# Turning activation tiles on TensorE instead of by DMA in an eight-core attention and feed-forward kernel

## The edit

Units 2 to 15 turn x1 and x3 on TensorE, into PSUM banks, and ScalarE evicts each tile; the DMA transposes go. The identity of the turns and the constant of the scores share one tile (`cb`), which SyncE reloads twice in a unit. The x of units 2 to 4 is kept from x1 to x3 rather than fetched again. Unit 1 sums the quarters of two weight pairs rather than three, unit 2 of three rather than two.

```diff
-PAIRS = {1: (1, 4, 7), 2: (2, 5), 3: (0, 3, 6)}
+PAIRS = {1: (2, 5), 2: (1, 4, 7), 3: (0, 3, 6)}
...
+        def x1_bank(a, j):
+            if a == 2:
+                return ta[j]
+            if a <= ST + 1:
+                return ta[3] if j % 2 else tf[1 if a <= ST else 3]
+            return ta[j % 3]
...
+                def x1_turn(a, j):                       # TensorE
+                    eng.wait_ge(a_x1, 4 * a + j + 1)
...
+                    else:
+                        eng.wait_ge(v_wo, 8 * (a - 1) + 8)
+                        if j == 3:
+                            eng.wait_ge(a_t1, turned(a, 0))
+                    for c in range(KC):
+                        ins = eng.transpose(
+                            x1_bank(a, j)[:, 128 * c:128 * c + 128], x1_slot(a, j)[:, 128 * c:128 * c + 128], eye[:])
+                    ins.then_inc(t_x1, 1)
...
                     sums_of(p, m, 2, pQ, sums[1])        # group(p, m), TensorE
+                    if p + 2 < units and m >= 6:
+                        x1_turn(p + 2, 2 * m - 12)
...
                     plain_half(p, m, 7, pf[1])
+                    if p + 2 < units and m >= 6:
+                        x1_turn(p + 2, 2 * m - 11)
...
+                    if p >= ST and p + 2 < units:        # downs(p), TensorE
+                        eng.wait_ge(a_t1, turned(p + 2, 3))
                     product(p, 0, 3, "Q", True)
...
                     product(p, 0, 7, "Q", False)
+                    if x3_late:
+                        x3_turn(a, 0)
                     eng.wait_ge(v_d, comb_no(p, 0, 2))
                     product(p, 0, 6, "X", False)
+                    if x3_late:
+                        x3_turn(a, 1)
                     eng.wait_ge(v_h, h_done(p))
                     product(p, 1, 4, "Q", True)
+                    if x3_late:
+                        x3_turn(a, 2)
...
                     product(p, 1, 5, "R", True)
+                    if x3_late:
+                        x3_turn(a, 3)
...
-                def x1_turn(a, j):                       # ScalarE
-                    eng.wait_ge(a_x1, 4 * a + j + 1)
+                def x1_evict(a, j):
+                    eng.wait_ge(t_x1, turned(a, j))
                     eng.wait_ge(t_v, 2 * a)
-                    eng.dma_start_transpose(out=xT_cols(xT1, j), in_=x1_slot(a, j)).then_inc(d_t1[j], 16)
+                    eng.activation(
+                        xT_cols(xT1, j), x1_bank(a, j)[:].rearrange("p (c s) -> p c s", s=128), AF.Copy).then_inc(a_t1, 1)
...
-                        if nxt and 3 <= m < 7:           # groups(p), ScalarE
-                            x1_turn(p + 2, m - 3)
+                        if nxt and m == 7:
+                            x1_evict(p + 2, 1)
                         silu_part(p, m, 4)
...
+                        if nxt and m == 6:
+                            x1_evict(p + 2, 0)
+                        if nxt and m == 7:
+                            x1_evict(p + 2, 2)
                         silu_part(p, m, 5)
+                        if nxt and m == 6:
+                            x1_apply(p + 2, 3)
+                        if nxt and m == 7:
+                            x1_evict(p + 2, 3)
...
                     r_copy(p, 0)                         # downs(p) from unit 4, ScalarE
-                    if more:
-                        x3_apply(a, int(p < ST))
                     c12_evict(p, 0)
                     if more:
-                        x3_turn(a, int(p < ST))
-                    if p >= ST:
-                        x3(a, 1)
+                        x3_apply(a, 0)
+                        x3_apply(a, 1)
                     c21_evict(p, 0)
-                    x3(a, 2)
-                    x3(a, 3)
+                    if more:
+                        x3_apply(a, 2)
+                        x3_apply(a, 3)
+                        x3_evict(a, 0)
+                        x3_evict(a, 1)
+                        x3_evict(a, 2)
                     r_copy(p, 1)
+                    if more:
+                        x3_evict(a, 3)
```

More of the change, by code:

```diff
@@ L121, in build_nc @@
         hx = E(nc.sbuf_tensor("hx", [128, 3 * HP * 128], BF16))
-        pf = [E(nc.psum_tensor(f"pf{i}", [128, 512], F32)) for i in range(2)]
         with contextlib.ExitStack() as pctx:
-            pf += [pctx.enter_context(nc.psum_tensor(f"pf{i}", [128, 512], F32)) for i in (2, 3)]
+            pf = [pctx.enter_context(nc.psum_tensor(f"pf{i}", [128, 512], F32)) for i in range(4)]
             pa = [pctx.enter_context(nc.psum_tensor(f"pa{i}", [128, 512], F32)) for i in range(4)]
         with contextlib.ExitStack() as pctx:
-            pt = [pctx.enter_context(nc.psum_tensor(f"pt{i}", [128, D], BF16)) for i in range(6)]
+            tf = [pctx.enter_context(nc.psum_tensor(f"tf{i}", [128, D], BF16)) for i in range(4)]
+            ta = [pctx.enter_context(nc.psum_tensor(f"ta{i}", [128, D], BF16)) for i in range(4)]
+        pt = tf[2:] + ta
         pX, pR, pQ = pf[2], pa[3], pf[3]
@@ L153, in build_nc @@
         d_id = sem("did")
+        d_eye = sem("deye")
+        d_ones = sem("dones")
         d_bo = sem("dbo")
-        d_t1 = [sem(f"dt1{j}") for j in range(4)]
-        d_t3 = [sem(f"dt3{j}") for j in range(4)]
+        t_x1 = sem("tx1")
+        t_x3 = sem("tx3")
+        a_t1 = sem("at1")
+        a_t3 = sem("at3")
         t_q = sem("tq")
@@ L288, in x_here @@
                 return 1
-            if again and u >= 2:
-                return 2 * u if u + 1 < units else 2 * u - 1
-            return {0: 1, 2: 2}.get(u, 2 * u - 3)
+            if again and u > ST:
+                return 2 * u - 3 if u + 1 < units else 2 * u - 4
+            return {0: 1}.get(u, max(u, 2 * u - 6))
         def x_sem(u, j):
@@ L296, in x1_slot @@
         def x1_slot(u, j):
-            return xh_slot((3, 0, 2, 3)[j] if u > 2 else j)
+            if u == 2 and j < 2:
+                return stage[:, D * j:D * j + D]
+            return xh_slot((3, 0, 2, 3)[j] if u > ST + 1 else j)
         def rows(u, j):
@@ L316, in stores, with turned, x3_bank @@
             return sum(1 for m in range(n + 1) if slot(m) == slot(n) and keeps(m))
+        def turned(a, j):
+            return 4 * (a - 2) + j + 1
+        def x1_bank(a, j):
[4 more added lines that the diff above has]
+            return ta[j % 3]
+        def x3_bank(a, j):
+            return ta[3] if j % 2 else tf[1 if a < ST else 3]
         def block_no(p, m, i):
@@ L495, in _ @@
                         load_x(u, j)
-                eng.wait_ge(t_gu, 18)
+                eng.wait_ge(t_gu, 12)
                 for j in range(4):
                     store_x2(0, j)
-                for k in range(16, 20):
-                    keep_gu(k)
                 for j in range(4 if units > 2 else 0):
@@ L503, in _ @@
                     load_x(2, j)
-                for k in range(20, HCN):
+                for k in range(16, HCN):
                     keep_gu(k)
@@ L507, in _ @@
                     store_x2(1, j)
-                for j in range(4 if units > 3 else 0):
-                    after_x1(2, j)
-                    load_x(3, j)
                 for p in range(units):
@@ L532, in _ @@
                                 after_x2(a, j)
[L533 to L537, removed]
+                                load_x(a + 1 if a <= ST else min(a + 2, units - 1), j)
+                            for j in range(4 if a == ST else 0):
+                                after_x1(a + 1, j)
+                                load_x(a + 2, j)
+                        if k == 2 and 2 <= a < units - 1:
+                            eng.wait_ge(t_x3, turned(a, 3))
+                            eng.wait_ge(t_x1, turned(a + 1, 3))
+                            eng.dma_start(out=cb[:], in_=c_blk[:, :]).then_inc(d_ones, 16)
+                        if k == 12 and a + 1 < units:
+                            eng.wait_ge(t_s, 2 * (a + 1) + 2)
+                            eng.dma_start(out=cb[:], in_=c_ident[:, :]).then_inc(d_eye, 16)
+                        if k in (9, 12) and ST <= a and a + 2 < units:
+                            after_x1(a + 2, k // 3 - 3)
+                            load_x(a + 1, k // 3 - 3)
                 for i in range(4):
@@ L690, in _ @@
                             l3(a, j, 1)
+                        if p + 2 < units:
+                            l1(p + 2, 0, 2)
+                            l1(p + 2, 2, 2)
                     for k in range(6):
@@ L695, in _ @@
                             l3(a, (0, 2, 4, 5).index(k), 1)
-                    if p == 0 and p + 2 < units:
-                        l1(p + 2, 0, 2)
-                        l1(p + 2, 2, 2)
+                    first = 0 < p < ST and p + 2 < units
+                    if first:
+                        l1(p + 2, 0, 1)
+                        l1(p + 2, 1, 1)
+                    if reload:
+                        eng.wait_ge(t_w, 8 * a + 8)
+                        if p < ST:
```

(204 more changed lines are left out.)

19 lines of the change are left out of this document (9 added, 10 removed).

## The computation

```python
def _L0_attn_ref(x, Wq, bq, Wk, bk, Wv, bv, Wo, bo):   # 16 heads of 64
    Q = x @ Wq + bq; K = x @ Wk + bk; V = x @ Wv + bv
    # segments of 512 rows, of which head h keeps rows h % 4, +4, ...: 128 rows
    scores = jnp.einsum('bnshd,bnshd->bnsh', Qs, Ks) * scaling   # row by row
    probs = jax.nn.softmax(scores, axis=2)                       # over the 128 rows
    attn = probs[..., None] * Vs
    return out @ Wo + bo               # out: attn in its rows, zeros elsewhere
def _L0_ffn_ref(x, w_gate, w_up, w_down):              # int32 weights, hidden 3072
    gate = jnp.einsum('bsd,hd->bsh', x, wg)            # weights times 1 / 127
    up = jnp.einsum('bsd,hd->bsh', x, wu)
    h = jax.nn.silu(gate) * up
    return jnp.einsum('bsh,dh->bsd', h, wd)
x = x + _layernorm(_L0_attn_ref(_layernorm(x), ...))
x = x + _layernorm(_L0_ffn_ref(_layernorm(x), ...))
```

## The kernel as it stood

| What | Value |
|---|---|
| Time, median of 3 runs | 2279.55 us (2271.92 to 2326.04) |
| The profiled execution's own time, and its span | 2255.53 us, 2254.0 us |
| Spans of the eight cores | 2221.7 to 2254.0 us |
| TensorE busy (slowest core) | 2109.4 us, 94% |
| VectorE, ScalarE, GpSimd busy | 1576.7, 725.8, 440.3 us |
| DMA queue of the transposes (q10) | 11.1% of the 16 DMA engines' span |
| ScalarE eviction of a turned tile (8 of them) | 1.02 us |

### One profiled run, no edit

How to read it: one execution, slowest core, us unless ns; L and a number is a source line. 1 busy time by engine, 2 the same in 40 slices (tenths; PEclk the granted TensorE clock), 3 DMA queues, 4 the chain that set the end, 5 groups by cost and what they waited for, 6 DMA issues and landing times.

```text
span 2254.0 us, 43479 instructions; the slowest of 8 cores (2221.7 to 2254.0 us)
## 1 busy us (share of the span) xinstructions
PE 2109.4 (94%) x12411; PEld 1216.2 (54%) x12618; DVE 1576.7 (70%) x3040; ACT 725.8 (32%) x1109; POOL 440.3 (20%) x970
## 2 busy tenths in 40 slices
PE   6998789999999999989999999999999999999997
PEld 4543334444456565554656656565565656557573
DVE  6534665665667878768786877868788786868763
ACT  3321212323234243332424334242333424233321
POOL 4231112022020311203022030311203031120301
PEclk9998899999999999999999999999999999999998
DMA  9999898999979879898997989889998988977672
GB/s 192 159 205 227 143 217 173 189 251 191 266 160 214 227 216 266 186 223 211 237 248 190 262 196 226 220 209 265 208 252 207 217 228 200 258 196 224 151 249 38
DMA packets 310056, 473.26 MB, mean 210 GB/s; under 512 B 139712, under 2 KB 143808, under 8 KB 309824
## 3 DMA queue, kind: packets, MB, share of 16 engines
q1 hardware_dynamic: 165632, 354.49, 52.8%
q0 software_dynamic: 25344, 85.99, 23.6%
q10 hardware_dynamic: 118848, 29.98, 11.1%
HBM read 407.45 MB, written 85.98 MB: 219 GB/s over the span
## 4 chain that ended last, share of the span: by engine, by line
PE 69%; DMA 12%; DVE 7%; issue 5%; ACTq 3%; ACT 2%; POOL 0%; SPq 0%; DVEq 0%; POOLq 0%
PE pf L856 16%; PE pf L867 12%; PE pf L955 8%; PE pa L955 7%; PE pa L743 6%; PE pa L856 6%; DMA gu<-scr_s 6%; PE pf L840 5%; PE pf L844 5%; ACTq L1619 2%; DMA xT<-xh 1%; DVE bn L1089 1%; ACTq L1624 1%; PE pa L808 1%; DVE bn L1090 1%
## 5 line engine op out<-in xcount | busy, mean ns | idle before, releaser
L856 PE MATMUL pf<-xs,gu 128*128 128x256 bf16 x3072 | 386.7, 274 | 22.9 <-DMA gu<-scr_s 21.5
L867 PE MATMUL pf<-xT,gu 128*128 128x512 bf16 x1473 | 356.4, 382 | 12.8 <-DMA gu<-scr_gu 9.4
L856 PEld LDWEIGHTS pf<-xs,gu 128*128 128x128 bf16 x3072 | 300.3, 98 | 86.9 <-issue 36.3
L572 POOL TENSOR_SCALAR stats<-stats 128x1 f32<-128x1 f32 (+2 forms) x189 | 79.9, 423 | 1304.8 <-DVE stats L1092 1298.7
L867 PEld LDWEIGHTS pf<-xT,gu 128*128 128x128 bf16 x1536 | 150.7, 98 | 169.3 <-issue 14.5
L1689 ACT ACTIVATE silu<-uw 128x256 bf16<-128x256 f32 x192 | 79.9, 416 | 324.6 <-DVE uw L1236 168.6
L743 PE MATMUL pa<-xT,wqkv_sb 128*128 128x512 bf16 x708 | 169.1, 384 | 13.0 <-DMA xT<-xh 9.0
L955 PE MATMUL pa<-wd_sb,h 128*128 128x512 bf16 x694 | 160.2, 379 | 3.3 <-DVE hx L1350 0.7
L955 PE MATMUL pf<-wd_sb,h 128*128 128x512 bf16 x704 | 159.3, 379 | 2.4 <-DVE uw L1375 1.3
L1177 DVE TENSOR_TENSOR h<-silu,pf 128x512 bf16<-128x512 bf16 x96 | 65.9, 687 | 135.0 <-PE pf L844 110.9
L1689 ACT ACTIVATE silu<-pf 128x512 bf16<-128x512 f32 x192 | 91.4, 488 | 183.9 <-PE pf L867 167.0
(11 more groups left out here) (135 smaller groups left out, 3369.3 us busy)
## 6 DMA issues: line engine op xcount, KB each, us to landing
gu<-scr_s SPq DMA_DIRECT2D x672, 256.0 KB, 5.2
x<-x SPq DMA_DIRECT2D x120, 512.0 KB, 6.2
gu<-scr_gu SPq DMA_DIRECT2D x192, 256.0 KB, 5.0
out<-x SPq DMA_DIRECT2D x64, 512.0 KB, 3.7
out<-y POOLq DMA_DIRECT2D x49, 512.0 KB, 6.5
gu<-wgu POOLq DMA_DIRECT2D x48, 512.0 KB, 11.4
out<-yx POOLq DMA_DIRECT2D x15, 512.0 KB, 7.3
wqkv_sb<-wqkv POOLq DMA_DIRECT2D x12, 512.0 KB, 9.7
```

The costliest lines, as they stand in the source:

```text
L572: eng.tensor_scalar(st(ve, w), stats[:, mv + 1:mv + 2 * w:2], eps, None, ALU.add).then_inc(g_ch, 1)
L856: ins = eng.matmul(bank[:, 256 * g:256 * g + 256], w[:, o:o + 128], rhs[:, c, :], start=(i < 3 and g == 0 and c == 0), stop=(c == 3), skip ...
L867: ins = eng.matmul(bank[:], w[:, 128 * kc:128 * kc + 128], half(xT3, kc), start=(kc == 0), stop=(kc == KC - 1))
```

## On the chip

Run time went up by 0.82%.

| | Before | After |
|---|---|---|
| Median of 9 runs | 2271.92 us | 2295.09 us |
| Time against before, with its 95% interval | 1 | 1.0082 (1.0048 to 1.0115) |
| Profiled execution and its span | 2255.53, 2254.0 us | 2286.36, 2284.8 us |
| Mean span of the eight cores, profiled | 2239.6 us | 2271.1 us |

The change made the kernel 0.8% slower, 0.0082 x 2271.92 = 18.6 us. That ratio leaves out the slow executions, in which the cores of a die ran at a lower granted clock, so it is not the quotient of the two medians. The two profiled executions lie 31 us apart; the one of before was among the quickest of its kernel.

A forecast was written before the change was run, and what follows sets the result against it. TensorE, busy 2109 of 2254 us, was taken as the bound. Added: 55 and 26, together 81 us; taken away: 30, 28 and 16.9, together 75 us; so 6 us slower, 2285 us, within a range of 2240 to 2330 us.

The forecast's parts named there:

- pauses that were there anyway: On TensorE, the forecast's case for a quicker end: the turns might fall into existing pauses; no size given.
- The turns: On TensorE in units 2 to 15: 112 tile turns at 0.49 us each, paid in full, add 55 us.
- The new wait: Ahead of the first down product from unit 4 on: waiting for the fourth x1 eviction adds 2.6 us in ten units, 26 us.
- The wait for the c12 eviction: TensorE's 16.9 us wait for c12's eviction goes, since ScalarE no longer issues x3 work ahead of it.
- Unit 1: Its gate and up stage, 137 us against unit 2's 102, gives back 30 of the 35 us.
- late transposes: In unit 1's gate and up stage: TensorE pauses for transposes that land late, part of the 30 us expected back.
- The pair of quarter sums: In unit 1's gate and up stage: pauses for quarter sums shrink with one weight pair fewer, part of the 30 us.
- The waits for weight blocks: TensorE's waits of 21.5 and 9.4 us nearly go as the transposes leave the DMA engines, 28 us saved.

## Review

### Why the forecast held, and which of its terms did not

The forecast was no change, 2285 us, 6 us above before. The kernel became 0.8% slower, 18.6 us (ratio 1.0082, 1.0048 to 1.0115): within the range of 2240 to 2330 us, on the slower side that the sum had.

**The main cause.** TensorE is the bound, and it pays for 112 tile turns in full, while one new wait behind them eats what the emptier DMA queues give back. Turning every tile twice cost 50 us more. That the first set costs as much shows in unit 14's down stage, whose four turns made it 1.79 us longer, 0.45 each; so the turns did not fall into pauses that were there anyway. The wait costs some 34 us (26 by the mean span of the eight cores, 2271.1 and 2244.7 us): with it split, so that the first down product waits only for the eviction whose bank it overwrites, the kernel took 2255.73 us, 0.9931 (0.9897 to 0.9966) of the kernel before. With that one wait placed finely the change is faster than before; as it was made it is slower.

**Where luck comes in.** The mechanism held, but most of the terms that were off were off to the same side: unit 1 gave back 13 us less than forecast, the wait for the c12 eviction some 10 less, and 12.5 us at the lower clock and 5 of short waits were not in the sum. Only the price of the turns was 6 us too high. The terms as measured (49, 25, 12.5 and 5 added, 17, 29 and 7 taken away) add up to 38 us, where the profiled spans of the eight cores lie 31 apart in the mean and the times 18.6. So the account closes to 10 or 20 us only, and it was the width of the range that took the misses in.

**The turns** were forecast at 0.49 us a tile, from a run of four tiles with little else around them, 55 us. Between matmuls they took 0.44, 49 us. In the Trainium skill, VectorE: DVE Perf Modes, section "The three transpose paths", gives 390 ns for a 128 x 128 turn on TensorE. Eight such blocks took 0.44 us here, back to back; an estimate by that figure of the Trainium skill, 3.1 us a tile, would be about seven times too high.

**The new wait** was forecast at 2.6 us in ten units, 26 us, since ScalarE does the fourth x1 eviction behind the last silu. The trace has 24.9 us in ten waits. What the forecast lacked is the clock: after most of these pauses of 2.5 us the granted clock fell, and 24 matmuls took 7.03 instead of 5.34 us. That adds up to 1.7 us each time; 60 of the 80 down stages of units 4 to 13 on the eight cores show it, 6 to 9 of ten on a core, 12.5 us a core.

**The wait for the c12 eviction** (ScalarE's copy of a finished product bank, ahead of a later product), 16.9 us before, was forecast to go, because ScalarE would no longer issue x3 work ahead of it. This step was wrong. ScalarE was not the limit: the eviction waits for VectorE's x rows of the next unit. The trace of before had it already, in unit 6, where VectorE ends the fourth row at 1035.24 us:

```profile
1033.96 1.28 DVE L1162 SCALAR_TENSOR_TENSOR x<-ao,stats,x 128x1024 f32<-128x1024 bf16 x1
...
1035.39 0.60 ACT L1750 ACTIVATE y<-pa 128x512 f32<-128x512 f32 x1 [3.85 <-DVE x L1162]
...
1036.13 5.34 PE L955 MATMUL pa<-wx,hx 128*128 128x512 bf16 x24 [1.50 <-ACT y L1750]
```

The wait only shrank to 9.5 us, while TensorE came later by the new pause; with the pause removed it was 16.9 us again, with ScalarE idle for 8.02 us ahead of the eviction.

**Unit 1** was forecast to give back 30 us. The 137 us that this was worked out from are the width of the window that was read; the stage began at 213.35 us and ended at 342.20. On that core, the one with the longest span, it took 128.9 us before and 101.4 after. The mean of the eight cores fell from 119.4 to 102.6 us, so 17 is the size. Of the causes named, late transposes are borne out: in the first 35 us of the stage TensorE waited 8.1 us on the mean core before, for transposed tiles that had not landed or behind a silu that ScalarE could start only when it had issued a transpose (13.20 us on core 6), and not at all after. The pair of quarter sums was not one, as far as the changed kernel shows: with the pairs put back as before the stage took 102.4 us. The later waits fell from 8.3 to 3.4 us and the granted clock rose from 0.94 to 0.99; how much of that is owed to the transposes, and how much to the second fetch of x, was not tried.

**The waits for weight blocks** were forecast to return 28 us. In units 4 to 13 the groups took 94.75 us before; four turns (1.76) and the pause (2.5) would make 99.0, and they took 96.14: 2.9 us a unit, 29 us. Of these, 21 are the waits themselves: in units 4 to 13 TensorE waited for weight blocks for 26.8 us before and 6.1 after, in the mean of the eight cores. Another 5 are the granted clock of the groups, which rose from 0.993 to 0.998. That it is the transposes' leaving, not a slower TensorE, follows from two kernels: with the wait split these waits were 6.7 us, and with every tile turned twice, where TensorE needs the blocks later still, 6.0. In the Trainium skill, Advanced Engine Details and Errata, section "X-Bar Transpose (TRN2)", calls transpose DMAs as fast as regular ones. Here the transposes' queue took 11.1% of the engines' span for 29.98 MB and the plain one 52.8% for 354.49 MB, 2.5 times the engine time for a byte: the measurement decides. An estimate by that sentence of the Trainium skill would give the transposes 4.5% of the engines' span, less than half.

**Not foreseen** were waits in the down stages of units 1 to 3. These stages took 36.9 us before and 42.4 on average after, 16 us in all, of which 24 of the 112 turns make 10.6; the rest is short waits of up to 2 us for VectorE and ScalarE.

### What to carry to other kernels

When work moves from a DMA queue to the engine that bounds the kernel, expect to pay for it in full there, as here, so count it first, and set against it only waits that the trace shows on that engine. A wait put ahead of a whole stage should ask for exactly what its first instruction overwrites: here one eviction too many, in ten units, cost some 34 us and turned a gain of 0.7% into a loss of 0.8%. Before a wait is booked as saved, look at what its releaser was itself waiting for.

### What the runs showed of the hardware

- A pause of TensorE can cost more than its length: after 2.5 us of idling the granted clock fell for a stretch in 60 of 80 down stages, on one core to a mean of 0.75 over 6.8 us, and 24 matmuls took 7.03 instead of 5.34 us. The pauses of 1.5 us ahead of the c12 product were not followed by it in the kernel with the wait split: one of its 80 down stages shows a lower clock, and they took 40.17 us, about the 38.61 of before plus four turns (1.76). Its cores had a mean granted clock of 0.992 to 0.996, against 0.986 to 0.990 in the changed kernel.
- Issuing a DMA transpose held ScalarE's instruction stream for 1.3 us as a rule, and on core 6 for 20.06, 5.14 and 13.20 us around the start of unit 1, where the packets of the 16 DMA engines, by the profile, took 1.15 (185 to 206 us) and 1.17 (206 to 228 us) times the engines' time. Each of the eight cores had one issue of 15 to 23 us there.
